# A graph network kernel: GpSimd's scatter starts after the sort of all chunks

## The diff under test

GpSimd waits for `worst_made`, which VectorE raises when all chunks have been ranked, before it scatters the first chunk. Nothing else differs.

```diff
                     if g + 1 in (16, 32, 48):
                         pool.sem_inc(spent, 1)
 
+            pool.wait_ge(worst_made, 1)
             for number in range(NCH):
                 scatter_chunk(Chunk(number // 2, number % 2), 4 if number == NCH - 1 else len(SPANS) + 1)
             for slot in (0, 1):
```

## The computation

```python
edge_index = jnp.stack([src, dst])
x = _layernorm(x + segment_sum(x[src], dst))                       # layer 0
x = _layernorm(x + gine(x, edge_attr, src, dst))                   # layer 1: relu(x[src] + edge_attr), summed by dst, two 32x32 products
x = _layernorm(x + segment_sum(x[dst] * edge_weight, src) @ weight)  # layer 2
x = _layernorm(x + gated(x, src, dst))                             # layer 3: norm * sigmoid gate * x[src], summed by dst
```

## Where the time went without the edit

| | |
|---|---|
| median of 3 runs | 11,625.41 us |
| the profiled execution's own time | 11,619.41 us |
| its span | 11,617.6 us |
| TensorE matmul busy | 6,135.1 us (53%) |
| VectorE busy | 6,782.9 us (58%) |
| ScalarE busy | 4,056.8 us (35%) |
| GpSimd busy | 3,188.6 us (27%) |

### One profiled run, no edit

How to read it: one execution, slowest core, us unless ns; L and a number is a source line. 1 busy time by engine, 2 the same in 40 slices (tenths; PEclk the granted TensorE clock), 3 DMA queues, 4 the chain that set the end, 5 groups by cost and what they waited for, 6 DMA issues and landing times.

```text
span 11617.6 us, 289050 instructions
## 1 busy us (share of the span) xinstructions
PE 6135.1 (53%) x120824; PEld 5556.0 (48%) x120824; DVE 6782.9 (58%) x8443; ACT 4056.8 (35%) x6116; POOL 3188.6 (27%) x3346
## 2 busy tenths in 40 slices
PE   3320032322232222279976666666666666688886
PEld 3320021212121112168875666666666666588886
DVE  5430031313131222289988888886777777898985
ACT  1110010101010010035535555554888888233331
POOL 4567666666666656520000000000000000000000
PEclk7655555555555555589988888886666676799997
DMA  8941111111111111045535555553555555455552
GB/s 141 158 81 25 24 21 24 22 24 21 24 22 23 23 22 23 18 138 170 170 101 197 191 195 194 190 194 120 186 186 184 186 187 172 129 170 169 170 169 81
DMA packets 1123617, 1319.70 MB, mean 114 GB/s; under 512 B 581317, under 2 KB 869253, under 8 KB 1122183
## 3 DMA queue, kind: packets, MB, share of 16 engines
q1 hardware_dynamic: 716445, 572.55, 19.2%
q10 hardware_dynamic: 302952, 675.90, 17.3%
q0 software_dynamic: 103168, 54.68, 2.2%
HBM read 902.26 MB, written 400.43 MB: 112 GB/s over the span
## 4 chain that ended last, share of the span: by engine, by line
issue 25%; DVE 19%; ACT 17%; another core or an unknown queue 17%; PE 13%; ACTq 4%; DMA 3%; DVEq 2%; SPq 0%
ACT far_now L1329 9%; DVE hot_d L926 9%; ACT near_now L1292 4%; PE banks L1433 4%; DMA source_marks<-near_now 3%; DVE hot_t L936 2%; PE banks L1523 2%; DVE left L1074 2%; DVE msg_z L1082 2%; ACT msg_z L1321 2%; PE banks L1416 1%; PE banks L1426 1%; PE banks L1427 1%; PE banks L1458 1%
## 5 line engine op out<-in xcount | busy, mean ns | idle before, releaser
L653 POOL DMA_INDIRECT slot_table<-recs,idx_now x3224 | 3143.3, 975 | 1371.5 <-issue 934.0
L776 DVE TENSOR_TENSOR before<-before,hot_h 128x1960 bf16<-128x1960 bf16 x156 | 189.5, 1215 | 2936.7 <-issue 1510.2
L1523 PE MATMUL banks<-hot_d,msg 128*96 128x256 bf16 x10192 | 1489.3, 299 | 541.8 <-DVE msg L1003 446.8
L1523 PEld LDWEIGHTS banks<-hot_d,msg 128*96 128x96 bf16 x10192 | 1215.9, 132 | 664.5 <-DVE msg L1003 411.7
L926 DVE TENSOR_TENSOR hot_d<-lodl,banks 128x2560 bf16<-128x2560 bf16 (+1 forms) x884 | 1484.8, 1680 | 17.1 <-remote 15.5
L1426 PE MATMUL banks<-hot_h,below 128*128 128x98 bf16 x3224 | 446.8, 241 | 1712.4 <-issue 1053.2
L1184 ACT CAST before<-banks 128x392 bf16<-128x392 f32 x832 | 432.7, 639 | 2613.1 <-remote 2227.1
L1433 PE MATMUL banks<-moved,hot_r 128*128 128x196 bf16 x3224 | 520.7, 299 | 1463.7 <-issue 1334.6
L1426 PEld LDWEIGHTS banks<-hot_h,below 128*128 128x128 bf16 x3224 | 342.3, 114 | 1805.8 <-issue 1286.0
L1329 ACT CAST far_now<-hot_td 128x1792 fp8e4<-128x1792 bf16 x728 | 1187.9, 1679 | 33.2 <-DVE hot_td L944 32.5
L1433 PEld LDWEIGHTS banks<-moved,hot_r 128*128 128x128 bf16 x3224 | 346.8, 113 | 1626.6 <-issue 1480.5
(11 more groups left out here) (187 smaller groups left out, 10603.1 us busy)
## 6 DMA issues: line engine op xcount, KB each, us to landing
lo_bc<-row_table ACTq DMA_DIRECT2D x364, 448.0 KB
dl_bc<-row_table SPq DMA_DIRECT2D x364, 448.0 KB, 4.3
target_marks<-far_now ACTq DMA_DIRECT2D x364, 448.0 KB, 3.5
dl_bc<-target_marks SPq DMA_DIRECT2D x364, 448.0 KB, 4.2
lo_bc<-row_table ACTq DMA_DIRECT2D x468, 320.0 KB
slot_table<-zeros SPq DMA_DIRECT2D x52, 1617.0 KB, 11.4
rec_in<-slot_table ACTq DMA_DIRECT2D x364, 231.0 KB, 2.7
source_marks<-near_now ACTq DMA_DIRECT2D x364, 224.0 KB, 2.3
```

The source lines that it names most:

```text
L653: pool.indirect_dma_start(out=slot_dram[c.number], out_offset=bass.IndirectOffsetOnAxis(ap=idx_now[:, c.slot, g:g + 1], axis=0), in_=recs[ ...
L1523: mm = t.matmul(banks[0:3 * D, 6 + blk.par, 0:WIN], rows[:, blk.slot, g, :], hot[:, blk.slot, g // 2, :, g % 2], start=(blk.b == 0 and g = ...
```

## Measured

The edit cost 5.1% of the run time.

The kernel got slower: 12,214.3 us (median of 8 runs, 12,191.92 to 12,227.16) against 11,623.59 us for the kernel before in the same comparison, a ratio of 1.0508 with a 95% interval of 1.0497 to 1.052. The profiled execution took 12,204.77 us, with a span of 12,203.0 us.

A forecast was written before the change was run, and what follows sets the result against it. The prediction took the scatter on GpSimd to stall the work beside it, first the sort, then the source sweep. Scatter some 900 us later, 865 us paid back: 35 to 45 us slower, 11,670 us, range 11,350 to 12,100.

The forecast's parts named there:

- Without the scatter beside it, the sort takes until about 1,420 us: Sort of the 52 chunks alone: about 26 us a chunk, ending at about 1,420 us with the first 82 us of setup.
- The scatter, freed of its waits for the sort's results, takes 4,500 us: Scatter on GpSimd after the sort: 4,940 us less 460 of waits for ranks, say 4,500, ending at about 5,920 us.
- the forecast 900: End of the scatter on GpSimd: expected some 900 us later than before, the cost of the change.
- Under the scatter the sweep has 1.71 to 2.34 matmuls per us: Source sweep beside the scatter: expected to crawl as the sort did, 7,700 to 10,500 matmuls in 4,500 us.
- pays back 865 us: Source sweep done under the scatter: at about 2.0 matmuls per us, 865 us of the delay are paid back.
- The upper bound of 2.34: Source sweep under the scatter at the sort's pace of 300 to 2000 us: 10,500 matmuls, worth 1,010 us.
- The time grows by 35 to 45 us: Whole kernel: the scatter's delay less what the source sweep pays back, giving 11,670 us; slower by over 0.2% had chance 0.50.
- the average of the sort: Sort under the scatter in the kernel before: 1.71 matmuls per us (1000 to 2000 us) or 2.34, applied to the source sweep.
- above all when it never pauses: Sort beside the scatter: the stream of scatters was read as slowing the other engines, most when without pauses; no size given.

## Looking back

### Why the prediction was wrong

The main cause of the 590 us is that the source sweep, which the change put beside GpSimd's scatter, got 0.43 matmuls per us there (1,722 in the 4,000 us from 2,000 us on) where it has 10.4 alone. Beside a run of indirect DMAs on GpSimd TensorE got its instructions at one in about 1.40 us within a block of the sweep, and between blocks it stood for some 33 us, while ScalarE and VectorE, for which it waits, started some 32 us after the last matmul that they in turn can have waited for. That it is these DMAs was shown by replacing them: with plain stores of the same pieces from SyncE the sweep had 10.4 matmuls per us, with plain stores from GpSimd 10.4, with memsets that kept GpSimd busy for 76% of the time 9.8; with the record loads left out and the indirect DMAs kept it had 0.40.

Point by point:

- *Without the scatter beside it, the sort takes until about 1,420 us.* Right: the scatter, which now waits for the sort's end, started at 1,352 us. That the scatter, and no semaphore, had slowed the sort is shown by it: 10.2 matmuls per us against 1.7 to 3.3.
- *The scatter, freed of its waits for the sort's results, takes 4,500 us.* Right for a scatter by itself, 4,448 us with the sweep held back. Beside the sweep it took 4,651 us. Its last DMA came 982 us later than before instead of the forecast 900.
- *Under the scatter the sweep has 1.71 to 2.34 matmuls per us, in the middle 2.0, as the sort had, which pays back 865 us.* This is the step that failed. The sweep had 0.43 per us from 2,000 to 6,000 us, and what was done of it under the scatter paid back 395 us (974 us of sweep were left after the scatter before, 579 us now). So 470 us are lost here, of the 545 us by which the forecast fell short; the later end of the scatter, 82 us, is most of the rest. (The upper bound of 2.34 was also a little too good: it gives 10,500 matmuls, and the sweep has 10,192.)
- *The time grows by 35 to 45 us, to 11,670 us.* The direction was right, at a chance of 0.50; the size was not: 590 us.

Why the average of the sort didn't carry over: it was a mean over paces that GpSimd's waits set. Where GpSimd had scattered without a wait for long enough, the sort of the kernel before had 0.43 matmuls per us (39 in 90 us), the very pace of the sweep now. While GpSimd waited for the sort's results, it had 9.1 (193 in 21.1 us), and in the 48 us after that wait still 5.1 (243). These waits, 460.5 us in 20 pieces, were read as a loss that the change would save. They were what kept the sort going: a sort that fell behind made GpSimd stop, and the stop let the sort catch up. The scatter does not wait for the sweep, so no such stop came once the sweep fell behind. Where GpSimd stopped for longer, while the zeroing of the tables loaded the DMA engines and the waits after 16 DMAs grew to as much as 13.0 us, the sweep had 4.1 matmuls per us (1,400 to 2,000 us). So the forecast's words "above all when it never pauses" named the condition, and the sum then used a pace measured with pauses.

Making GpSimd wait for the sweep at each chunk brought the sweep to 1.9 matmuls per us and took 389 us off. It shows that the pace hangs on GpSimd's waiting for the work beside it, and not on the sweep itself. But not every stop helps: in the changed kernel GpSimd stopped 22 times between 2,000 and 6,100 us, for up to 7.0 us each and for a reason that the profile doesn't name, and the sweep stayed at 0.43, while in the run with the added wait a stop of 4.2 us (from 4,118 us on) was followed by 80 matmuls in 12 us. What sets these stops apart isn't shown.

The Trainium skill, SBUF — State Buffer, section "SBUF: two separate sides", says of the engines' ports to SBUF that only the pair which VectorE and GpSimd share causes contention, and that TensorE and ScalarE never wait for anyone there. This trace does not contradict that for a tile's data: a matmul under the scatter took 0.37 us at half clock, and 0.41 us without any scatter. But TensorE's matmuls per us fell to 4% of their pace, so the rule must not be read as "GpSimd can't slow TensorE". The Trainium skill, DMA: Bandwidth & Descriptors, section "SWDGE vs HWDGE vs iDMA", lists direct and indirect DMAs of GpSimd alike as software-generated; the run with plain stores from GpSimd (10.4 matmuls per us) shows that this common property isn't the cause.

Open stays what in the indirect form holds the others back, and by which path: no run took apart the reading of indices, the scattered rows and the writing of descriptors. Open is also which of the two parts of the loss comes first. ScalarE and VectorE are late as well, by some 32 us a block. But 20 weight loads and 20 matmuls in a block's 56.0 us are one instruction in 1.40 us over the whole block too, and the twelve matmuls that TensorE does at once after its wait may be what had gathered for it meanwhile. So the traces don't tell a slow supply of instructions from a late passing on of semaphores.

### What to carry to other kernels

Before overlapping two stages, look at the pace of the one while the other really runs: cut the windows at the waits, not at round numbers, since a mean over stretches with and without pauses describes neither. A wait that lies between two stages may be the regulator that keeps both moving, and a stage moved out of its reach loses it. Where GpSimd has a long run of indirect DMAs, let it wait for whatever must advance beside it, or count on almost nothing advancing. Here such a wait won back 389 of the 590 us, and the kernel before, in which the sort made GpSimd wait, stayed the faster one by 206 us.

### What the runs showed of the hardware

- Beside a run of GpSimd's indirect DMAs (one every 1.26 us, with a wait of about 2 us after 16) TensorE got one instruction in 1.40 us within a block of matmuls, and ScalarE and VectorE started some 32 us after the last matmul that they can have waited for. Its granted clock stood at 0.50, the level of 1.2 GHz, with TensorE busy for 9% of the 4,000 us looked at. The clock is not the loss: a matmul took 0.37 us of its 2.80.
- The hold isn't there at once. With GpSimd made to wait for the sweep at each chunk (7.4 us in the cycle looked at), TensorE had its full pace, 64 matmuls, in the first 6 us of new DMAs, and 0.7 per us only after some 55 us. In the changed kernel neither the waits of about 2 us after every 16 DMAs nor the 22 unexplained stops of up to 7.0 us brought such a recovery.
- Plain stores issued by GpSimd took 0.537 us of it each against 0.959 us (medians) and left TensorE 9.2 to 10.4 matmuls per us.
